# Attention passes of a graph network: the value product reads its weights from PSUM instead of SBUF

**Profiler page.** The page is one execution under the profiler, slowest core; times in us unless marked ns, Lnnn a source line. Parts: engine busy times, 40 slices in busy tenths (PEclk is TensorE's granted clock), DMA queues, the critical chain, the costliest instruction groups (busy, mean ns, idle before and its releaser), DMA issues. The chain is left out here.

```text
span 7761.1 us, 113158 instructions
## 1 busy us (share of the span) xinstructions
PE 4734.6 (61%) x32954; PEld 3871.0 (50%) x32954; DVE 4459.9 (57%) x16073; ACT 2013.5 (26%) x4736; POOL 5374.7 (69%) x5311
## 2 busy tenths in 40 slices
PE   4699888566666557777755666654555556444442
PEld 3466665466666446666635555543444444333332
DVE  9999999577777653333347777765444442111114
ACT  9455444111111231111121111112222323111110
POOL 0477777477777557777757777765777773777775
PEclk9999999798888755555577777766565568555555
DMA  0122221577666446666547777763555552333333
GB/s 15 31 56 56 53 53 43 138 173 172 170 171 171 105 91 136 134 134 135 129 145 218 215 217 220 218 171 92 155 157 156 155 155 75 104 105 104 105 104 80
DMA packets 1304022, 992.26 MB, mean 128 GB/s; under 512 B 287713, under 2 KB 1192995, under 8 KB 1303411
## 3 DMA queue, kind: packets, MB, share of 16 engines
q0 software_dynamic: 183088, 354.04, 18.9%
q1 hardware_dynamic: 700995, 378.73, 17.4%
q10 hardware_dynamic: 419328, 252.26, 12.1%
HBM read 615.45 MB, written 368.89 MB: 127 GB/s over the span
## 5 line engine op out<-in xcount | busy, mean ns | idle before, releaser
L1000 POOL DMA_INDIRECT l_rows<-tab,by_src x1664 | 1728.9, 1039 | 611.0 <-issue 506.5
L1000 POOL DMA_INDIRECT l_rows<-tab,by_dst x832 | 909.1, 1093 | 325.4 <-issue 253.5
L1000 POOL DMA_INDIRECT l3a_rows<-tab,by_dst x832 | 804.2, 967 | 296.2 <-issue 253.0
L1000 POOL DMA_INDIRECT l3b_rows<-tab,by_dst x832 | 793.8, 954 | 294.4 <-issue 253.4
L802 POOL DMA_INDIRECT sorted_dst<-pay,place_i x783 | 792.3, 1012 | 276.3 <-issue 237.8
L1147 PE MATMUL l_ps_z<-l_win,l_sel_t 128*128 128x128 f32 x3328 | 720.0, 341 | 246.3 <-DMA l_rows<-tab,by_dst 220.8
L1453 PE MATMUL l3b_ps_o<-l3b_rows,l3b_sel 128*128 128x128 f32 x1664 | 425.6, 437 | 631.6 <-DMA l3b_rows<-tab,by_dst 631.6
L1147 PEld LDWEIGHTS l_ps_z<-l_win,l_sel_t 128*128 128x128 f32 x3328 | 578.1, 239 | 271.2 <-issue 243.9
L1453 PEld LDWEIGHTS l3b_ps_o<-l3b_rows,l3b_sel 128*128 128x128 f32 x1664 | 370.4, 328 | 687.1 <-issue 687.1
L1453 PE MATMUL l3a_ps_o<-l3a_rows,l3a_sel 128*128 128x128 f32 x1664 | 400.9, 416 | 487.2 <-DMA l3a_rows<-tab,by_dst 487.2
L1480 DVE TENSOR_SCALAR l3b_sel<-iota,by_dst 128x128 f32<-128x128 f16 x832 | 185.2, 301 | 860.5 <-PE l3b_ps_o L1453 857.1
(11 more groups left out here) (428 smaller groups left out, 12014.6 us busy)
## 6 DMA issues: line engine op xcount, KB each, us to landing
parts<-l_sums ACTq DMA_DIRECT2D x416, 264.0 KB
l_win<-win SPq DMA_DIRECT2D x1664, 64.0 KB
parts<-l3a_sums SPq DMA_DIRECT2D x208, 512.0 KB, 3.0
l_row<-slot_rows ACTq DMA_DIRECT2D x624, 128.0 KB, 3.1
parts<-l_sums ACTq DMA_DIRECT2D x208, 272.0 KB, 4.3
parts<-l3b_sums SPq DMA_DIRECT2D x208, 256.0 KB, 2.3
low_bc<-lo_rows SPq DMA_DIRECT2D x194, 256.0 KB
l_rows<-tab,by_src POOLq DMA_INDIRECT x1664
```

The source lines that it names most:

```text
L1000: pool.indirect_dma_start(rows[:, q, g, :], None, table, bass.IndirectOffsetOnAxis(ap=index[:, k * G + g:k * G + g + 1], axis=0))\
```

**Old kernel.**

| what | value |
|---|---|
| median of 3 runs | 7765.26 us (7763.34 to 7771.33) |
| profiled execution, its own time | 7762.85 us |
| its span | 7761.1 us |
| mean granted TensorE clock (share of full speed) | 0.715 |
| busy over the span: PE, DVE, ACT, POOL | 4734.6, 4459.9, 2013.5, 5374.7 us |
| busy from 2200 to 2400 us (first attention pass): PE, DVE, ACT, POOL | 135.59, 146.19, 38.20, 156.41 of 200 us |
| busy from 4600 to 4800 us (second attention pass): PE, DVE, ACT, POOL | 117.51, 144.09, 37.56, 155.94 of 200 us |
| share of DMA engines' time in these two stretches | 0.70, 0.79 |

**Computes.**

```python
# layer 0, with a self loop for every node            # layer 2, also with self loops
e      = leaky_relu(x_l[src] + x_r[dst], 0.2)         # att   = sum(Qh[row] * Kh[col], -1)
logits = einsum('ehc,hc->eh', e, att)                 # alpha = segment_softmax(att, row)
p      = exp(logits - segment_max(logits, dst)[dst])  # msg   = Vh[col] * alpha[:, :, None]
alpha  = p / segment_sum(p, dst)[dst]                 # out   = segment_sum(msg, row)
msg    = x_l[src] * alpha[:, :, None]
out    = segment_sum(msg, dst)
```

**Patch.** In both attention passes the value product takes its broadcast operand from `ps_p` in PSUM, and no longer from the copy in `val`. ScalarE's copy stays, since the matmul sums its columns, and VectorE still waits for that copy. The next transpose into `ps_p` now waits for the value product before it, not for the copy alone.

```diff
@@ attention_pass, TensorE @@
                 if 0 <= k - 3 < GROUPS:
                     j = k - 3
                     pe.wait_ge(exp_done, j + 1)
-                    wait_count(pe, weight_done, j)
+                    wait_count(pe, val_done, j)
                     pe.transpose(ps_p.rearrange("p g h -> p (g h)"), weight[:, j % 2], c.ident[0:hg, 0:hg])\
                       .then_inc(weight_ps, 1)
@@ attention_pass, VectorE @@
                     dve.wait_ge(weight_done, j + 1)
                     dve.tensor_tensor(val[:, j % 2, :, 0:D].rearrange("p g (h d) -> p g h d", h=heads),
                                       rows[:, j % RING, :, v0:v0 + D].rearrange("p g (h d) -> p g h d", h=heads),
-                                      replicate(val[:, j % 2, :, D:w], 3, width), ALU.mult).then_inc(val_done, 1)
+                                      replicate(ps_p, 3, width), ALU.mult).then_inc(val_done, 1)
```

**Estimate beforehand.** GpSimd's back-to-back indirect gathers were taken to pace both attention passes. Of their 257 us excess over 954 ns each, three quarters, about 195 us, was taken as removed: 7765 - 195 = 7570 us, between 7520 and 7670.

**After the run.** Faster: a run takes 2.0% less time than it did.

The changed kernel takes 7614.33 us (median, 7608.36 to 7619.17), beside 7770.49 us for the kernel before in the same runs: a ratio of 0.9799, with a 95% interval from 0.9789 to 0.981, or about 156 us less.

The account below looks back on a forecast made before the run.

Parts of the forecast that it names:

- 195 us less in GpSimd's gathers: Both attention passes: about three quarters of the gathers' 257 us excess over 954 ns each removed, taking 7765 us to 7570.
- the rival of the forecast: Gathers: the excess comes from their own traffic, the value product never held GpSimd; about 7765 us, under one chance in ten.
- the product's own duration unchanged: Value product on VectorE: its time stays, 0.69 us with an operand in PSUM, 0.67 without.
- the transpose's later release hidden: Transpose into PSUM: waiting for the value product should hide in VectorE's slack; otherwise, at the strongest, about 7835 us.
- Three quarters of that: Gathers' 257 us excess over 954 ns each: three quarters taken as removed by the change, about 195 us.
- 116 us: First attention pass: excess of its 832 gathers over 954 ns each, 0.139 us apiece, put down to two-SBUF-operand VectorE instructions.
- at most 141 us: Second attention pass, sharing its row with the edge pass: upper bound on gather excess, 1664 x 0.085 us.
- what remains is the backward maximum scan: Attention passes on VectorE: after the change, only this scan, 0.40 us with two SBUF operands, still holds back gathers.

**Why the time fell, and why by less than forecast.**

The forecast was 7570 us, between 7520 and 7670, from 195 us less in GpSimd's gathers. The measured time is 7614.33 us, 156 us less (ratio 0.9799, 0.9789 to 0.981).

**The main cause: a VectorE product with both operands in SBUF holds back GpSimd's gathers, and these pace both attention passes.** The forecast said so, and it held. An extra product of the same shape and duration, added to the changed kernel, gave 7843.53 us with both operands in SBUF and 7595.43 us with one of them in PSUM. The gathers took 259.1 us less in the second, and the kernels differ by 248.1 us, with the same gathers to make; so the rival of the forecast, that the gathers' own traffic makes them long and the product never holds them, falls. With the change itself the gathers lost 157.5 us, and the span 155.1. In 1000 us of the first attention pass (1550 to 2550) before the change, 176 of 177 gathers that began from 0.66 us ahead of a product up to its end were longer than undisturbed ones (0.954 us), and ended 0.83 us after it in the median. After the change the gathers that began inside the product took 0.95 us in the median of either attention pass, as undisturbed; before, 1.20 and 1.22.

The Trainium skill (SBUF — State Buffer, "Who interferes with whom") states that a VectorE instruction with two SBUF inputs contends with a GpSimd instruction that reads SBUF, and the runs agree. The same section infers that a product of two tensors does not hold back descriptor generation. For these indirect gathers the measurement says otherwise and decides: 1152 against 982 ns a gather in the first pass with the extra product in its two forms, both operands in SBUF and one in PSUM.

**No cost in VectorE or TensorE.** The forecast had the product's own duration unchanged and the transpose's later release hidden. Both held: the product took 669 ns before and 665 after in the median, and the transpose waited for it once, for 1.3 us. With the transpose's later release alone, and the product's weights still read from SBUF, the kernel took 7769.65 us, a ratio of 1.0 (0.9991 to 1.001). VectorE had slack: 0.67 us more work for each of 416 groups, with one SBUF operand, did not make the kernel slower.

**What was mis-sized: the share that the change removes.** The gathers of the kernel before exceeded 954 ns each by 257 us in sum, in the two attention passes and in the edge pass between them, which shares a row of the page with the second. Three quarters of that were taken as removed. It was 157.5 / 257, 61%. The first pass kept to three quarters (87.7 of 116 us), the other two did not: 69.8 of at most 141 us, some 10 of which were never to be had, since the edge pass's own gathers take 967 ns both before and after.

In the second attention pass the hold of the product went, but part of the gain was lost to other instructions. Gathers that ran beside the product (it ran in their first 0.95 us, here and below) had 111.4 of the pass's 130.6 us of excess before the change. Afterwards the excess was 60.9 us and lay elsewhere. 31.4 us were in gathers beside the spread mask (the 128x512 zeros and ones with which TensorE spreads the nodes' rows to a group's edges), and 28.1 in gathers beside the tile masks (four of 128x128, for the sums). Before the change one gather of that pass began inside the spread mask, afterwards 91 did: the gathers ran at other places against VectorE's instructions once the product let them go. The forecast took the rest of the excess as it stood, without this shift. The counts show the shift; no run separates it from the rest of the change.

**The step behind it that failed: "what remains is the backward maximum scan".** The forecast named it as the one other instruction with two operands in SBUF. With that scan's second operand moved to PSUM as well the kernel took 7600.89 us, 13 us less, with an interval that overlaps that of the change alone, and only the first pass's gathers became shorter, by 7.2 us. More was held by instructions with one tensor in SBUF that the forecast had left out. The first is the spread mask, made from 16-bit numbers in 0.47 us, where other VectorE instructions of 512 elements take 0.65 to 0.69. With the mask made by a slower form (0.73 us) with a third operand in PSUM, the kernel took 7583.94 us, a ratio to before of 0.9739 (0.9718 to 0.9759), and the gathers lost 32.4 us. In the second attention pass they lost 28.1 us (854.6 to 826.5 in sum), where the scan's edit had left 854.3: there the spread mask was by far the larger of the two. (The first pass's lost 9.9 us; the edge pass's, on which the edit does not act, took 5.6 us more in that run.) The Trainium skill (VectorE: DVE Perf Modes, "Mode 2×_2P") describes a mode in which a single tensor is read through both ports; that the mask runs in it was not shown, but its pace and its hold on the gathers agree.

With spread mask and scan changed together 56 of the 257 us of excess were left. The trace puts 38.5 of them into gathers that ran beside the tile masks, which are made from 16-bit numbers too, and 12.7 into the edge pass, whose own spread mask was left as it was. That these masks hold the gathers is read from where the long gathers lie (222 of 536 beside a tile mask, 7 of the other 1128); no run changed them.

**What to carry to other kernels.**

Where GpSimd issues indirect gathers back to back and their mean in the page is well above their median in the rows by tile, look in the timeline for the VectorE instruction that overlaps the long ones. Moving one of its two operands to PSUM freed the gathers here at no cost in that instruction, and even a slower instruction was worth having for it: VectorE's own busy time said nothing about what it cost. When the share that such a change removes is to be forecast, count every VectorE instruction that overlaps a long gather, masks made from a single tensor too. Count also those that no gather begins in yet: in the second pass one gather of 832 began inside the spread mask before the change, and 91 after it.

**What the runs showed of the hardware that was not expected.**

- A gather that had already begun was held too. One that began 0.60 us ahead of the product took 2.11 us in place of 0.95, and ended 0.84 us after the product's end, almost as long as a whole gather; one that began inside the product took 1.20 us and ended 0.82 us after it. In the first pass before the change, 76 gathers began up to 0.66 us ahead of a product and took 1.81 us in the median; after it there were 82, with a median of 0.95. So the hold costs most for a gather that is well under way.
- The hold is one-sided for the product: with two SBUF operands it took 668 to 693 ns in all 416 groups, with gathers running beside it 0.30 us apart. It is not so for the spread mask: in the changed kernel 29 of the 38 spread masks that began 0.5 to 0.7 us into a gather took over 0.52 us, and 8 of the other 378 did.
- An instruction with one tensor in SBUF, the mask from 16-bit numbers in 0.47 us, made a gather that began inside it take 1.12 us; in a 0.73 us form with an operand in PSUM the gather took 0.96.
